# Causal attention scores: key products at exact width, and the mask product ahead of them

**Profiler page.** The page is one execution under the profiler, slowest core; times in us unless marked ns, Lnnn a source line. Parts: engine busy times, 40 slices in busy tenths (PEclk is TensorE's granted clock), DMA queues, the critical chain, the costliest instruction groups (busy, mean ns, idle before and its releaser), DMA issues.

```text
span 648.3 us, 13219 instructions
## 1 busy us (share of the span) xinstructions
PE 597.9 (92%) x3970; PEld 504.9 (78%) x3970; DVE 524.1 (81%) x1142; ACT 482.8 (74%) x1104; POOL 317.8 (49%) x169
## 2 busy tenths in 40 slices
PE   2269999999999999999999999999999999999964
PEld 2257888887888888888888888888888888887853
DVE  6747888787888888788887888788887878789886
ACT  2248788787878788787878788787878788786821
POOL 2407455380917455381918455381818365470330
PEclk9769999999999999999999999999999999999985
DMA  5372836546372835546372836546472826544002
GB/s 161 81 183 61 197 76 133 124 95 160 72 166 63 195 76 131 123 100 152 80 163 57 199 72 137 122 104 143 92 159 49 207 65 144 120 106 94 1 1 65
DMA packets 42312, 73.37 MB, mean 113 GB/s; under 512 B 6960, under 2 KB 13360, under 8 KB 42288
## 3 DMA queue, kind: packets, MB, share of 16 engines
q1 hardware_dynamic: 41424, 71.85, 48.2%
q10 hardware_dynamic: 864, 1.22, 0.5%
HBM read 4.89 MB, written 1.05 MB: 9 GB/s over the span
## 4 chain that ended last, share of the span: by engine, by line
PE 75%; DMA 7%; SPq 6%; DVE 4%; POOL 4%; issue 2%; ACT 2%; POOLq 0%; ACTq 0%; DVEq 0%
PE ring_ps L994 17%; PE s_ps L949 11%; PE s_ps L950 9%; PE o_ps L962 9%; PE o_ps L963 8%; PE ring_ps L975 6%; DMA k_st<-qk_pair 6%; PE ring_ps L928 4%; SPq L391 3%; PE ring_ps L921 2%; PE s_ps L952 2%; PE ring_ps L923 2%; PE ring_ps L922 2%; SPq L387 2%; POOL qk_pair L476 1%
## 5 line engine op out<-in xcount | busy, mean ns | idle before, releaser
L732 DVE TENSOR_REDUCE neg_max<-s_ps 128x1 f32<-128x128 f32 (+7 forms) x256 | 192.8, 753 | 56.9 <-PE s_ps L952 55.7
L758 DVE TENSOR_TENSOR pt_lo<-ring_ps,pt_hi 128x512 fp32r<-128x512 f32 (+3 forms) x384 | 204.6, 552 | 29.3 <-ACT pt_hi L590 22.7
L590 ACT ACTIVATE pt_hi<-ring_ps 128x512 fp32r<-128x512 f32 (+3 forms) x384 | 180.9, 490 | 61.3 <-PE ring_ps L994 56.6
L574 ACT ACTIVATE p<-s_ps,neg_max 128x128 f32<-128x128 f32 (+7 forms) x256 | 189.9, 742 | 29.3 <-DVE neg_max L732 29.2
L472 POOL TENSOR_TENSOR qk<-qk,cos_s 128x1024 f32<-128x1024 f32 x30 | 71.9, 2397 | 222.4 <-DMA qk_swap<-qk 222.4
L994 PE MATMUL ring_ps<-ident,p 128*128 128x128 f32 x1152 | 176.4, 274 | 1.7 <-DVE pt_lo L758 1.5
L949 PE MATMUL s_ps<-k_st,q_st 128*128 128x512 f32 (+1 forms) x384 | 153.7, 400 | 20.1 <-DMA k_st<-qk_pair 19.0
L962 PE MATMUL o_ps<-pt_hi,v_st 128*128 128x512 f32 (+2 forms) x384 | 148.3, 392 | 0.0
L994 PEld LDWEIGHTS ring_ps<-ident,p 128*128 128x128 f32 x1152 | 130.6, 141 | 12.5 <-DVE pt_lo L758 1.7
L950 PE MATMUL s_ps<-k_st,q_st 128*128 128x512 f32 (+1 forms) x384 | 134.6, 358 | 0.0
L963 PE MATMUL o_ps<-pt_lo,v_st 128*128 128x512 f32 (+2 forms) x384 | 129.1, 347 | 0.0
(11 more groups left out here) (88 smaller groups left out, 540.1 us busy)
## 6 DMA issues: line engine op xcount, KB each, us to landing
k_st<-qk_pair SPq DMA_DIRECT2D x128, 256.0 KB, 3.7
qk_swap<-qk SPq DMA_DIRECT2D x128, 128.0 KB, 2.3
q_st<-qk_pair SPq DMA_DIRECT2D x128, 128.0 KB, 3.5
w_qkv<-in_qkv_wT SPq DMA_DIRECT2D x8, 192.0 KB, 2.4
y<-in_x SPq DMA_DIRECT2D x4, 256.0 KB, 7.3
w_out<-in_out_wT SPq DMA_DIRECT2D x16, 64.0 KB, 2.3
out_y<-y SPq DMA_DIRECT2D x1, 1024.0 KB, 5.1
cos_s<-in_cos ACTq DMA_DIRECT2D x1, 512.0 KB, 4.9
```

Source lines behind the costliest of these rows:

```text
L574: nc.scalar.activation(probs[c][:, o:o + w], s_cols(u, j)[:, 0:w], ACT.Exp, bias=neg_max[:, 4 * u + j:4 * u + j + 1], accum_out=row_sum[:, ...
L590: nc.scalar.activation(pt_hi[c][:, o + pad:o + w], bank(item)[:, 0:w - pad], ACT.Copy).then_inc(pt_hi_ready, 1)
L732: nc.vector.tensor_reduce(neg_max[:, 4 * u + j:4 * u + j + 1], s_cols(u, j)[:, 0:w], AX.X, ALU.max, negate=True).then_inc(max_ready, 1)
L758: nc.vector.tensor_tensor(pt_lo[c][:, o + pad:o + w], bank(item)[:, 0:w - pad], pt_hi[c][:, o + pad:o + w], ALU.subtract).then_inc(pt_spli ...
```

**Old kernel.**

| | us |
|---|---|
| time, median of 3 runs | 650.82 (649.8 to 651.27) |
| span of the profiled execution | 648.3 |
| TensorE busy (products) | 597.9, 92% |
| VectorE busy | 524.1, 81% |
| ScalarE busy | 482.8, 74% |
| GpSimd busy | 317.8, 49% |
| key products, high part (L949) | 153.7, 384 of them, 400 ns |
| key products, low part (L950) | 134.6, 384 of them, 358 ns |
| mask products (L952) | 59.4, 256 of them, 232 ns |
| TensorE waiting for the spread keys (L949) | 19.0, of it 14.5 at once |

**Computes.**

```python
B, T, D = 2, 1024, 128            # shapes of x as given
H, DH = 16, 64
x = x + attention(layernorm(x))   # q, k with rotary embedding
scores = einsum('bhqd,bhkd->bhqk', q, k) * DH ** -0.5
scores = where(tril(ones((t, t))), scores, -inf)
attn = softmax(scores)
out = einsum('bhqk,bhkd->bhqd', attn, v)   # then out @ out_w.T
x = x + top2_experts(layernorm(x))  # 8 experts with a capacity: an expert
                                    # that gets more rows than it adds nothing
```

**Change tried.** Tiles of an odd number of blocks are computed at their exact width (that of one block stays at two). Tiles of 5 and 7 blocks are placed 128 columns into their pair of banks, so the two products of each kind are 384 + 256 and 384 + 512 columns. The mask product is the first of the tile and starts the accumulation; the products over the bank that holds the diagonal accumulate onto it. VectorE and ScalarE read the shifted columns.

```diff
+        def s_span(u, j):
+
+            n = 4 * UNITS[u][1] + j + 1
+            first = P if n in (5, 7) else 0
+            return first, first + n * P
...
-                nc.scalar.activation(probs[c][:, o:o + w], s_cols(u, j)[:, 0:w], ACT.Exp,
+                nc.scalar.activation(probs[c][:, o:o + w], s_cols(u, j)[:, slice(*s_span(u, j))], ACT.Exp,
...
-                nc.vector.tensor_reduce(neg_max[:, 4 * u + j:4 * u + j + 1], s_cols(u, j)[:, 0:w], AX.X, ALU.max,
+                nc.vector.tensor_reduce(neg_max[:, 4 * u + j:4 * u + j + 1], s_cols(u, j)[:, slice(*s_span(u, j))], AX.X, ALU.max,
...
-                width = (qt + 2) // 2 * 2 * P
+                first, end = s_span(u, j)
+                end = max(end, 2 * P)
...
-                for lo in range(0, width, 512):
-                    hi = min(lo + 512, width)
-                    diag = lo <= qt * P < hi
-                    o = s_cols(u, j)[:, lo:hi]
-                    nc.tensor.matmul(o, q, k_st[:, b % 2, h, 0, lo:hi], start=True, stop=False)
-                    mm = nc.tensor.matmul(o, q, k_st[:, b % 2, h, 1, lo:hi], start=False, stop=not diag)
-
-                mm = nc.tensor.matmul(s_cols(u, j)[:, qt * P:(qt + 1) * P], ident_b[:, :], mask[:, :],
-                                      start=False, stop=True)
+                diag = first + qt * P
+
+                nc.tensor.matmul(s_cols(u, j)[:, diag:diag + P], ident_b[:, :], mask[:, :], start=True, stop=False,
+                                 skip_group_check=True)
+                for lo, hi in ((first, min(512, end)), (512, end)):
+                    if hi <= lo:
+                        continue
+                    o, keys = s_cols(u, j)[:, lo:hi], slice(lo - first, hi - first)
+                    masked = lo <= diag < hi
+                    nc.tensor.matmul(o, q, k_st[:, b % 2, h, 0, keys], start=not masked, stop=False,
+                                     skip_group_check=masked)
+                    mm = nc.tensor.matmul(o, q, k_st[:, b % 2, h, 1, keys], start=False, stop=True,
+                                          skip_group_check=masked)
                 mm.then_inc(scores_ready, 1)
```

More of the change, by code:

```diff
@@ L729, in maxes @@
             def maxes(p, b, u, j):
-                w = (4 * UNITS[u][1] + j + 1) * P
                 dve.wait_ge(scores_ready, at(S_STEP, p, b, 4 * u + j + 1))
-                nc.vector.tensor_reduce(neg_max[:, 4 * u + j:4 * u + j + 1], s_cols(u, j)[:, 0:w], AX.X, ALU.max,
+                nc.vector.tensor_reduce(neg_max[:, 4 * u + j:4 * u + j + 1], s_cols(u, j)[:, slice(*s_span(u, j))], AX.X, ALU.max,
                                         negate=True).then_inc(max_ready, 1)
```

**After the run.** Faster: a run takes 1.0% less time than it did.

| | before | after |
|---|---|---|
| time, median | 650.77 us (649.8 to 651.27, 4 runs) | 644.21 us (643.57 to 644.52, 4 runs) |
| ratio | | 0.9896, 95% interval 0.9882 to 0.991 |
| span of the profiled execution | 648.3 us | 642.3 us |
| TensorE busy | 597.9 us | 588.7 us |
| TensorE waiting for the spread keys | 19.0 us | 22.6 us |

The account below looks back on a forecast made before the run. The prediction took TensorE to bound the kernel: 650.8 - 11.5 for the widths + 4 for the mask's order = 643.3 us. With perhaps half a microsecond to one not passed on, it forecast 644.0 us, range 639.5 to 649.5.

Parts of the forecast that it names:

- TensorE sets the pace: In the stretch from 317.50, TensorE is busy 37.36 of 37.50 us, so what leaves its stream should reach the end.
- The widths take 11.5 us from the stream: Score tiles of 3, 5 and 7 key blocks: 192 products lose 128 columns each, 0.06 us apiece, 11.5 us saved.
- The mask in front costs 4 us: Mask product moved to the front of score tiles: more exposed weight loads, 3 x 16 x 0.08 = 4 us lost.
- The count behind those 4 us: Per step, 16 places with an exposed load against 13 before, some 0.08 us each; the mask's own cost unchanged.
- Half a microsecond to one is not passed on: Where TensorE comes to wait for the exponentials or spread keys, perhaps 0.5 to 1 us of the saving is lost.
- The strongest way to slower: Load behind the mask adds to what all 256 tiles pay: 20.5 us added, 660 us; chance of slower 0.07.

**Why the prediction was right, and where a step of it was not.**

The forecast was 644.0 us, 644.21 were measured. The main cause of the outcome is that TensorE's stream sets the time and became shorter: 192 key products lost 128 columns each, 0.06 us apiece. With those exact widths alone, the mask left at the end, the kernel took 642.61 us, 8.0 us less than before; with the mask in front on top of that it took 644.21, 1.6 us more. That 1.6 is within the scatter of the two kernels, but the cost of the order is clear where TensorE waits for nothing (4.7 us, below).

A step is one of the 16 rounds of the attention, with 16 score tiles each. TensorE waits for the keys of a step before its first and its fifth score tile. To see TensorE alone, these waits were taken out of three kernels: the load of the next weights was moved behind the first half of the keys in SyncE's queue, and GpSimd's low part of q and k was cut to 8 of every 512 columns. The kernel before then took 641.59 us, exact widths with the mask last 630.0, the whole change 634.74.

Point by point:

- **TensorE sets the pace.** Right: 37.36 of 37.50 us busy before, and its chain passes savings on, though not all of them.
- **The widths take 11.5 us from the stream.** Right. With the waits for the keys taken out of both kernels, the widths brought 11.6 us (641.59 to 630.0).
- **The mask in front costs 4 us.** The sign and nearly the size: 4.7 us in the same kernels (630.0 to 634.74). Alone, with the old widths and the waits in place, it cost 2.4 us (653.03 against 650.6).
- **The count behind those 4 us.** This is the step that failed: "With the mask in front every tile pays once, 16 places, and what follows the tile never pays", against 13 places before, and "The mask itself costs its 0.04 to 0.06 us either way". The mask does not cost the same either way. Between transposes it takes 0.07 us at the tile's end and 0.11 in front: +0.04 us in such a tile, where the count had none. And an output product behind a mask pays as well, which the count left out; the 16 output products in a row take 1.70 us up to the next value product after the change, where they took 1.76 behind a mask. The two errors went opposite ways, so that the 4 us came near 4.7 is luck. With the mask in front only in the six tiles of a step that something other than a transpose follows, the kernel took 640.32 us, 2.3 less than with all masks last; with the mask in front only in the other ten it took 646.08, 3.5 more.
- **Half a microsecond to one is not passed on.** The sum for the whole change holds: without the waits it brings 6.9 us (641.59 to 634.74), with them 6.6. For its terms it does not. Of the widths' 11.6 us 3.6 were lost, and of the order's 4.7 us 3.1 were never seen, because a slower TensorE waits less. The forecast subtracted a small loss from a small net; had the change been the widths alone, 11.5 us less one would have been forecast and 8.0 measured. That the total met the forecast to 0.2 us is luck: two shortfalls of over 3 us each, which it did not foresee, nearly cancel.

What takes the 3.6 us is a longer wait of TensorE before the first and the fifth score tile of a step. Measured from start to start, against the kernels without these waits, 14 steps hold 9.0 us of it before, 12.5 with the widths alone and 9.2 after the change. The profile's own column of idle time gives 19.0, 23.9 and 22.6 us, of which about 14.5 are at the start of the kernel; it leaves out what lies under the modelled end of the product before. The first tile waits only in every second step, those in which SyncE's queue issues the load of the next weights ahead of the keys, and it issues it only after TensorE's last value projection; from that load to the first score tile it is 6.46 us before and 6.43 after. The fifth tile waits in nearly every step, behind ScalarE's high part of q and k, followed by 2.39 us of GpSimd. Two edits against both, at once, removed the waits and brought the full distance back; no run has one of them alone. A first guess, that GpSimd's rotation was the brake, was wrong: with one of its products cut to 8 of 512 columns the kernels took 650.43 and 642.34 us, unchanged.

The strongest way to slower, 20.5 us for a load exposed in all 256 tiles on top of the old ones, did not occur. The places behind the masks did stop paying: after a tile with its mask first, a value product of 512 columns holds the next back 0.23 us (305.90 to 306.13), and behind the mask it was 0.32 (308.39 to 308.71).

With the old widths the order cost 2.4 us and not 4.7. The waits account for most of the rest: they are 7.2 us in 14 steps of that kernel against 9.0 before. What stays open is why the mask in front shortens the waits by 3.3 us with exact widths and by only 1.8 with the old ones, and why the six tiles gained 2.3 us, where about 1 us was expected.

**What to carry to other kernels.**

Cost a short product by what stands behind it, not by its own columns. In this kernel it was paid in the next weight load, and its best place was ahead of the product with the quickest load: a transpose's takes 0.14 us on average, that of a key, value or output product 0.19. Before booking a saving of the busiest engine, follow what it waits for back to where it starts; if that is the engine itself a fixed time earlier, part of the saving turns into waiting, and a loss is softened in the same way. When two terms of opposite sign share such a wait, a right total does not show that either term is passed on in full.

**What was not expected of the hardware.**

A product's start in the trace can be earlier than the end of its weight load: behind the mask the key product is recorded at 325.64, its load ends at 325.81. It starts after 0.03 us and then holds the next back 0.32 us instead of 0.23. Four transposes up to such a product look 0.36 us long and up to a mask 0.44, for the same four. Distances are safe only from one product to the same kind of product further on. The load of the queries takes 0.19 us but two such loads start 0.11 us apart, so they overlap. The granted clock can make one execution of a kernel stand apart: in the profiled one of the mask first with the old widths (654.19 us, the median is 653.03) the last step took 36.31 us, against 34.63 before. TensorE had sat idle for 1.46 us, and the granted clock was then 0.62 in the stretch from 602 to 604 us and 0.53 from 604 to 606, near the lower of its two levels (1.2 GHz); behind the same idle time, 1.49 us, the kernel before kept 1.00.
